# Seven full-array matmuls nobody reads, in each step of a chunked recurrence

## Chip, cores and metric

One of the cores of a Trainium2 chip. The metric is the device time of the whole program in microseconds, the median of several runs.

## What is computed

A one-layer language model tower over 8 sequences of 512 tokens, 256 channels, in fp32: an embedding, a linear-attention layer with 16 heads of 16 channels, and a mixture of 8 experts (two per token) beside a shared one. What matters here is the middle part, a delta rule in chunks of C tokens, which runs as a recurrence over the chunks (here C = 32, the algebra being the same for any chunk):

```
def step(carry, xs):
    W_t, W_avg = carry
    i, Ki, Qi, Vi, Bi = xs
    T = jnp.tril(Bi @ KiT, k=-1)
    inv = jnp.linalg.inv(eyeC + T)
    Ui = inv @ (Vi - Bi @ W_t)
    W_new = W_t + KiT @ Ui
    ...
    W_avg_new = coef1 * W_avg + coef2 * W_t + KiT @ (Ui * w_i)
    O_i = Qi @ W_avg * a + Qi @ W_t * c + T_mat * (Qi @ KiT) @ Ui
```

Then come an rms norm per head, the output projection, the residual, a layer norm and the router's scores.

## The kernel before, in words

The program has three blocks. The first projects and convolves, makes the Gram matrices and the inverses, and stores for each chunk a record in DRAM. The second is the recurrence, the one that is changed. The third routes the tokens and runs the experts.

The recurrence has NT = 32 steps: 16 chunks (`NC_BATCH`) for the first four sequences, then 16 for the last four. Four sequences are processed at once, one in each lane of 32 partitions. A step `s` with `chunk(s) = 0` starts from an empty state and skips the reads; the last chunk skips `grow`. TensorE's order is written out by hand. In step `s` it does:

- `read_k(s)` (L822): minus beta k times the state, into `p_r`; VectorE adds the record's part (`rho_out`, L1014)
- `read_q(s)` (L849): q times the state, into `p_o`
- `route(s-4)` (L905): router scores of an earlier step
- `apply(s)` (L835): the inverse times rho, 64 products of 32x32 by 16 columns, into `p_u`; ScalarE copies it to `u` (L933)
- `turn_o(s-1)` (L880): two transposes
- `grow(s)` (L860): 16 products that add to the state sums `p_w`; VectorE masks them to `state` (L1021)
- `inside(s)` (L870): 64 small products with the masked scores, into `p_o`; its last one counts `o_summed`
- `turn_xn(s-2)` (L896): two transposes into `p_r`
- `project(s-1)` (L887): two products of 256 columns

An fp32 product leaves two MATMUL and two LDWEIGHTS records in the trace, a transpose one of each. VectorE and ScalarE run the same steps in orders of their own (norms, residual, picks), and VectorE also finishes the last inverses in the first ten steps.

SyncE's queue brings the operands. `load_record(s)` loads the 896 KB record of a step into a ring of three (`RING`), and waits until `inside(s-3)` has ended. `load_kq(n)` loads k and q of four steps, 12 DMAs of 128 KB, into one of two buffers `nk`, `qq`; it is issued at once, behind the record of step 4n-1. GpSimd zeroes the `nk` buffers ahead of the recurrence and scales each q group when it has landed (L805). ScalarE's queue stores `xn` and `xnT` of each step.

Of the kernel before, what the change touches and what calls it, by code (L numbers as in the profile page):

```python
# [106 lines left out]
def build(nc, ids, ids_lane, emb, wqkv, wbeta, wout, router, conv_w, qkv_b, bbeta, bout, rms, const, w_in, w_sw, w_out, out,  # L107
# [9 lines left out]
    with ExitStack() as top:  # L117
# [6 lines left out]
        def sem(ctx, name):  # L124
            return ctx.enter_context(nc.semaphore(name))
# [565 lines left out]
        with ExitStack() as ctx:  # L691
            def pair_of(name, shape):
                return [sb(ctx, f"{name}{q}", shape) for q in range(2)]
# [8 lines left out]
            sT = [r[:, AT_SCORES:AT_INVERSE].rearrange("p (h i) -> p h i", h=H) for r in record]  # L702
            xT = [r[:, AT_INVERSE:AT_BV].rearrange("p (h i) -> p h i", h=H) for r in record]
            bv = [r[:, AT_BV:RECORD] for r in record]
            nk = pair_of("nk", [P, GROUP, HQ, P])
            qq = pair_of("qq", [P, GROUP, HQ, P])
            rho = pair_of("rho", [P, D])
            u = pair_of("u", [P, D])
            state = pair_of("state", [P, GROUP, HQ, 4 * DH])
# [15 lines left out]
            best_f = pair_of("best_f", [P, TOP])  # L725

            p_w = ps(ctx, "p_w", [P, GROUP, 2 * D])
            p_r = ps(ctx, "p_r", [P, KH, P])
            p_rf = p_r[:].rearrange("p k l -> p (k l)")
            p_u = ps(ctx, "p_u", [P, D])  # L730
            p_o = ps(ctx, "p_o", [P, D])
            p_x = ps(ctx, "p_turn", [P, KH, P])
            p_xf = p_x[:].rearrange("p k l -> p (k l)")
# [4 lines left out]
            s_qq, s_nk, s_xn_out, s_xnT_out = (  # L738
                [sem(ctx, f"b_{n}{i}") for i in range(2)] for n in ("q_loaded", "k_loaded", "xn_stored", "xnT_stored"))
# [17 lines left out]
            with nc.Block() as block:  # L757
                @block.sync
                def _(sp):
                    for dst, src in ((wout_in[:], wout), (router_sb[:], router), (rms_sb[:], rms)):  # L760
                        sp.dma_start(dst, src).then_inc(s_weights, 16)

                    def load_kq(n):
                        if n >= 2:
                            sp.wait_ge(S["o_summed"], TILES * (n - 1))
                        i = n % 2
                        for f in range(4):
                            sp.dma_start(nk[i][C * f:C * f + DH], kT_dram[n // TILES, n % TILES, f * DH:(f + 1) * DH]).then_inc(s_nk[i], 16)
# [12 lines left out]
                    sp.wait_ge(s_xst, 16 * HP * (B - 2))  # L781
                    for s in range(NT):
                        if s == 6:
                            store_inverse(sp, B - 2)
                        if s == 12:
                            store_inverse(sp, B - 1)
                        if s == NC_BATCH:
                            sp.wait_ge(s_xst, 16 * HP * B)
                        load_record(s)
                        if s == 0:  # L790
                            sp.wait_ge(s_zeroed, 2)
                            load_kq(0)
                        if s % TILES == TILES - 1 and s + 1 < NT:
                            load_kq(s // TILES + 1)

                @block.gpsimd
                def _(pool):
                    for i in range(2):
                        pool.memset(nk[i][:], 0.0).then_inc(s_zeroed, 1)

                    for n in range(NT // TILES):
                        t = n % TILES
                        for b in range(GROUP):
                            pool.wait_ge(s_qq[n % 2], 16 * 8 * (n // 2 + 1))
                            pool.tensor_tensor(qq[n % 2][:, b], qq[n % 2][:, b],  # L805
                                               table("q_scale")[:, t * P:(t + 1) * P].unsqueeze(1).to_broadcast([P, HQ, P]),
                                               ALU.mult).then_inc(S["q_scaled"], 1)

                @block.tensor
                def _(pe):  # L810
                    def read_k(s):
                        if chunk(s) == 0:
                            return
                        n4 = s // TILES
                        pe.wait_ge(s_nk[n4 % 2], 16 * 4 * (n4 // 2 + 1))
                        pe.wait_ge(S["state_ready"], 2 * states(s - 1))
                        if s >= 3:
                            pe.wait_ge(S["xnT_ready"], s - 2)
                        tok = slice(s % TILES * C, s % TILES * C + C)
                        for n in range(HQ):  # L820
                            for b in range(GROUP):
                                ins = pe.matmul(p_rf[lane(b), n * 4 * DH:(n + 1) * 4 * DH], nk[n4 % 2][:, b, n, tok],  # L822
                                                state[s % 2][:, b, n, :], start=(n == 0), stop=True, skip_group_check=True)
                        ins.then_inc(S["r_summed"], 1)

                    def apply(s):
                        pe.wait_ge(s_rec[s % RING], 16 * (s // RING + 1))
                        if chunk(s):
                            pe.wait_ge(S["rho_ready"], reads(s))
                        if s:  # L830
                            pe.wait_ge(S["u_ready"], s)
                        src = rho[s % 2] if chunk(s) else bv[s % RING]
                        for hd in range(H):
                            for b in range(GROUP):
                                ins = pe.matmul(p_u[lane(b), hd * DH:(hd + 1) * DH], xT[s % RING][lane(b), hd, :],  # L835
                                                src[lane(b), hd * DH:(hd + 1) * DH], start=(hd == 0), stop=True, skip_group_check=True)
                        ins.then_inc(S["u_summed"], 1)

                    def read_q(s):
                        if s:  # L840
                            pe.wait_ge(S["o_ready"], s)
                        if chunk(s) == 0:
                            return
                        n4 = s // TILES
                        pe.wait_ge(S["q_scaled"], GROUP * (n4 + 1))
                        tok = slice(s % TILES * C, s % TILES * C + C)
                        for n in range(HQ):
                            for b in range(GROUP):
                                pe.matmul(p_o[lane(b), n * 4 * DH:(n + 1) * 4 * DH], qq[n4 % 2][:, b, n, tok],  # L849
                                          state[s % 2][:, b, n, :], start=(n == 0), stop=False, skip_group_check=True)  # L850

                    def grow(s):
# [56 lines left out]
                    for s in range(NT + 4):  # L909
                        if s < NT:  # L910
                            read_k(s)
                            read_q(s)
                        if s >= 4:
                            route(s - 4)
                        if s < NT:
                            apply(s)
                        if 1 <= s <= NT:
                            turn_o(s - 1)
                        if s < NT:
                            grow(s)  # L920
                            inside(s)
                        if 2 <= s < NT + 2:
                            turn_xn(s - 2)
                        if 1 <= s <= NT:
                            project(s - 1)

                @block.scalar
                def _(act):
                    def u_out(s):
                        act.wait_ge(S["u_summed"], s + 1)  # L930
                        if s >= 2:
                            act.wait_ge(S["o_summed"], s - 1)
                        act.copy(u[s % 2][:], p_u[:]).then_inc(S["u_ready"], 1)  # L933

                    def oT_out(s):
                        act.wait_ge(S["o_turned"], s + 1)
# [29 lines left out]
                    def xnT_out(s):  # L966
                        act.wait_ge(S["xn_turned"], s + 1)
                        if s >= 2:
                            act.wait_ge(s_xnT_out[s % 2], 16 * (s // 2))
                            act.wait_ge(S["scored"], s - 1)  # L970
                        act.copy(xnT[s % 2][:], p_r[:]).then_inc(S["xnT_ready"], 1)

                    def store_xnT(s):
                        act.wait_ge(S["xnT_ready"], s + 1)
# [537 lines left out]
```

## Time and profile before

| | |
|---|---|
| median of 3 runs | 1565.72 us (1561.6 to 1572.38) |
| the profiled execution, own time | 1569.14 us |
| its span, first to last instruction | 1567.3 us |
| mean granted TensorE clock | 0.801 |
| TensorE busy | 1215.7 us, 78% of the span |
| VectorE, ScalarE, GpSimd busy | 766.0, 421.5, 322.0 us |

The profile comes from one execution. A group's busy time is the union of its instructions; "idle before" is how long its engine did nothing just ahead of them, and what ended that. "issue" means that the engine waited for nothing that the profile shows. The granted clock is a share of 2.4 GHz. L12 is line 12 of the kernel.

### The profile page before, as it was taken

The numbers are of one execution on the slowest core, as the hardware profiler recorded it, in microseconds if no ns is written. First come the engines' busy times: TensorE is split into PE (matmuls) and PEld (weight loads), VectorE is DVE, ScalarE is ACT, GpSimd is POOL, SyncE is SP. The second block draws the span as 40 slices with busy tenths as digits, with TensorE's granted clock in tenths as the row PEclk, the third lists the DMA queues.
The fourth block names the chain that finished last, engine by engine and source line by source line (L and its number), as shares of the span: only waits on it lengthen the run. The fifth ranks groups of instructions, "written<-read, shape, count | busy, mean of one in ns | idle before, by whom it ended". The sixth has DMA issues, their size and how long they took to land. (4 is left out here: it accounts for less than half of the span.)

```text
span 1567.3 us, 39283 instructions
## 1 busy us (share of the span) xinstructions
PE 1215.7 (78%) x16670; PEld 844.5 (54%) x16670; DVE 766.0 (49%) x1737; ACT 421.5 (27%) x841; POOL 322.0 (21%) x309
## 2 busy tenths in 40 slices
PE   4745566576562387697778796999999999999997
PEld 2532444443441265576667674555566666666664
DVE  4589999999996256643334345122111111111111
ACT  3542443453451011111111111332122222222221
POOL 3684101000000111001101100664012222222222
PEclk9876787777686556655565655999999999999999
DMA  7633545545546845445452524984122323232222
GB/s 279 194 104 95 144 134 132 142 134 136 134 134 162 187 120 127 110 128 140 121 134 95 133 71 141 335 287 126 48 37 45 48 45 48 45 48 44 46 47 31
DMA packets 165674, 184.74 MB, mean 118 GB/s; under 512 B 80612, under 2 KB 140932, under 8 KB 160640
## 3 DMA queue, kind: packets, MB, share of 16 engines
q1 hardware_dynamic: 131216, 149.68, 33.7%
q0 software_dynamic: 16368, 19.96, 7.3%
q10 hardware_dynamic: 17920, 12.59, 3.0%
q8 instruction: 135, 2.21, 0.6%
q14 instruction: 35, 0.29, 0.1%
HBM read 102.18 MB, written 86.26 MB: 120 GB/s over the span
## 5 line engine op out<-in xcount | busy, mean ns | idle before, releaser
L1417 DVE TENSOR_TENSOR hid_all<-p_s,silu 128x512 f32<-128x512 f32 x103 | 71.2, 692 | 378.5 <-PE p_s L1268 249.7
L1467 POOL DMA_INDIRECT out_h<-y_sb,x_in x71 | 110.7, 1560 | 360.6 <-DVE y_sb L1429 342.8
L1325 ACT ACTIVATE silu<-p_m 128x512 f32<-128x512 f32 x103 | 61.5, 597 | 327.9 <-PE p_m L1261 223.4
L172 DVE TENSOR_TENSOR xt<-xt,prod 128x62 f32<-128x62 f32 (+15 forms) x248 | 143.0, 577 | 4.3
L1283 PE MATMUL p_y<-wo,hid_all 128*128 x568 | 134.4, 380 | 0.8 <-ACT hid_all L1342 0.8
L1261 PE MATMUL p_m<-wi,xT_c 128*128 x284 | 133.5, 593 | 0.5 <-ACT xT_c L1338 0.5
L1268 PE MATMUL p_s<-ws,xT_c 128*128 x284 | 133.6, 593 | 0.0
L169 DVE TENSOR_TENSOR prod<-nx,xt 128x62 f32<-128x62 f32 (+15 forms) x248 | 131.5, 530 | 2.6
L405 PE MATMUL p_p<-xT,wqkv_sb 128*128 128x512 f32 x192 | 105.3, 706 | 12.3 <-ACT xT L504 12.3
L599 DVE SCALAR_TENSOR_TENSOR cv<-raw,conv_sb,cv 128x512 f32<-128x512 f32 x144 | 108.1, 755 | 13.4 <-ACT raw L510 12.4
L1283 PEld LDWEIGHTS p_y<-wo,hid_all 128*128 128x128 f32 x568 | 102.5, 190 | 12.4 <-issue 1.4
L468 PE MATMUL p_g<-kqM,kT 32*32 32x128 f32 x2048 | 53.1, 386 | 70.9 <-DVE sT L678 51.5
L1021 DVE TENSOR_TENSOR state<-p_w,cst_early 128x512 f32<-128x512 f32 x60 | 38.7, 686 | 141.6 <-PE p_w L860 141.6
L805 POOL TENSOR_TENSOR qq<-qq,cst_early 128x512 f32<-128x512 f32 x32 | 34.3, 1104 | 331.8 <-DMA qq<-q_channels_dram 331.8
L468 PEld LDWEIGHTS p_g<-kqM,kT 32*32 32x32 f32 x2048 | 45.7, 138 | 76.3 <-issue 72.8
L870 PE MATMUL p_o<-u,record 32*32 32x16 f32 x4096 | 65.9, 209 | 23.4 <-issue 23.2
L835 PE MATMUL p_u<-rho,record 32*32 32x16 f32 x3840 | 50.1, 192 | 38.7 <-issue 38.7
L405 PEld LDWEIGHTS p_p<-xT,wqkv_sb 128*128 128x128 f32 x192 | 41.0, 228 | 65.7 <-issue 41.9
L870 PEld LDWEIGHTS p_o<-u,record 32*32 32x32 f32 x4096 | 60.4, 149 | 29.5 <-issue 25.1
L1261 PEld LDWEIGHTS p_m<-wi,xT_c 128*128 128x128 f32 x284 | 53.9, 190 | 38.4 <-issue 34.8
L860 PE MATMUL p_w<-u,record 32*128 32x64 f32 x960 | 60.0, 405 | 17.1 <-issue 15.7
L1429 DVE COPY y_sb<-p_y 128x256 f32<-128x256 f32 x71 | 30.2, 425 | 85.5 <-PE p_y L1283 85.5
(141 smaller groups left out, 1991.7 us busy)
## 6 DMA issues: line engine op xcount, KB each, us to landing
record<-step_records_dram SPq DMA_DIRECT2D x32, 896.0 KB, 5.0
slots_in_dram<-h SPq DMA_DIRECT2D x9, 1040.0 KB, 10.0
x_in<-slots_in_dram SPq DMA_DIRECT2D x71, 130.0 KB, 2.1
step_records_dram<-kk SPq DMA_DIRECT2D x32, 256.0 KB
chunk_gram_dram<-ng SPq DMA_DIRECT2D x32, 256.0 KB, 3.4
nx<-chunk_gram_dram SPq DMA_DIRECT2D x8, 1024.0 KB, 4.9
xt<-in_const SPq DMA_DIRECT2D x8, 1024.0 KB, 8.1
step_records_dram<-sT SPq DMA_DIRECT2D x32, 256.0 KB
```

The lines of the kernel that those rows point to most:

```text
L169: ins = dve.tensor_tensor(pr, nx[b % 2][:, m, :, 0:m].rearrange("p e k -> p k e").unsqueeze(3).to_broadcast([P, m, 2, w]), xt[b % 2][:, m, ...
L172: ins = dve.tensor_tensor(kept, kept, pr, ALU.add)
L405: ins = pe.matmul(p_p[n % 2][:], wqkv_sb[:, k, p, m * P:(m + 1) * P], xT[:, k, :], start=(k == 0), stop=(k == KH - 1))
L468: ins = pe.matmul(p_g[c * C:(c + 1) * C, g % 4, t % 2, g // 4, :], kT[r, g // 4, tok], kqM[r, g // 4, :, :, tok].rearrange("p w e i -> p ( ...
L599: ins = dve.scalar_tensor_tensor(cv[:, p, m, :], raw[:, p, m, j:j + L], conv_sb[:, p, m, j:j + 1], cv[:, p, m, :], ALU.mult, ALU.add)
L870: ins = pe.matmul(p_o[lane(b), hd * DH:(hd + 1) * DH], sT[s % RING][lane(b), hd, :], u[s % 2][lane(b), hd * DH:(hd + 1) * DH], start=(chun ...
L1261: ins = pe.matmul(p_m[n % 2][:], xT[s % 2][:, k, :], wi[:, e, k, :], start=(k == 0), stop=(k == KH - 1))
L1268: ins = pe.matmul(p_s[n % 2][:], xT[s % 2][:, k, :], ws[:, e, k, :], start=(k == 0), stop=(k == KH - 1))
L1283: ins = pe.matmul(p_y[s % 2][:, 0, :], hidT[s % 2][:, f * P:(f + 1) * P], wo[:, e, f, :], start=(f == 0), stop=(f == FK - 1))
L1325: act.activation(silu[n % 2][:], p_m[n % 2][:], ACT.Silu).then_inc(S["silu_ready"], 1)
L1417: dve.tensor_tensor(dst, p_s[n % 2][:], silu[n % 2][:], ALU.mult).then_inc(S["hid_ready"], 1)
L1467: pool.indirect_dma_start(token_rows, bass.IndirectOffsetOnAxis(x_in[s % X_IN][:, D:D + 1].bitcast(U32), 0), y_sb[s % 2][:], None, compute ...
```

## The change

- TensorE gets a helper `keep_clock(free)`: one fp32 product of the 128x128 identity with 256 columns of a constant table, written to a part of PSUM that nothing reads. Each step issues it seven times: twice in `apply` ahead of the wait for rho, twice ahead of `grow`, twice ahead of `inside`, once behind `inside`.
- `p_r` and `p_u` become halves of tiles twice as wide; the other halves take these products. In `apply` the wait for `u_ready` moves ahead of the wait for `rho_ready`.
- `nk` and `qq` get three buffers instead of two, with semaphores and zeroing to match.
- `load_kq(n, f)` loads a quarter (one k DMA, two q DMAs), and each step's record is followed by the quarter `s % 4` of the next group, instead of all twelve behind every fourth record. The first group is still loaded at once.

```
-            nk = pair_of("nk", [P, GROUP, HQ, P])
-            qq = pair_of("qq", [P, GROUP, HQ, P])
+            nk = [sb(ctx, f"nk{i}", [P, GROUP, HQ, P]) for i in range(RING)]
+            qq = [sb(ctx, f"qq{i}", [P, GROUP, HQ, P]) for i in range(RING)]
...
-            p_r = ps(ctx, "p_r", [P, KH, P])
-            p_rf = p_r[:].rearrange("p k l -> p (k l)")
-            p_u = ps(ctx, "p_u", [P, D])
+            p_r2 = ps(ctx, "p_r", [P, 2, KH, P])
+            p_r = p_r2[:, 0]
+            p_rf = p_r.rearrange("p k l -> p (k l)")
+            p_u2 = ps(ctx, "p_u", [P, 2, D])
+            p_u = p_u2[:, 0]
...
-                    def load_kq(n):
-                        if n >= 2:
-                            sp.wait_ge(S["o_summed"], TILES * (n - 1))
-                        i = n % 2
-                        for f in range(4):
-                            sp.dma_start(nk[i][C * f:C * f + DH], kT_dram[n // TILES, n % TILES, f * DH:(f + 1) * DH]).then_inc(s_nk[i], 16)
-                        for f in range(4):
-                            for half in range(2):
-                                sp.dma_start(qq[i][C * f + DH * half:C * f + DH * half + DH],
-                                             qT_dram[n // TILES, n % TILES, f * DH:(f + 1) * DH]).then_inc(s_qq[i], 16)
+                    def load_kq(n, f):
+                        i = n % RING
+                        if n >= RING and f == 0:
+                            sp.wait_ge(S["o_summed"], TILES * (n - RING + 1))
+                        sp.dma_start(nk[i][C * f:C * f + DH], kT_dram[n // TILES, n % TILES, f * DH:(f + 1) * DH]).then_inc(s_nk[i], 16)
+                        for half in range(2):
+                            sp.dma_start(qq[i][C * f + DH * half:C * f + DH * half + DH],
+                                         qT_dram[n // TILES, n % TILES, f * DH:(f + 1) * DH]).then_inc(s_qq[i], 16)
...
                         if s == 0:
-                            sp.wait_ge(s_zeroed, 2)
-                            load_kq(0)
-                        if s % TILES == TILES - 1 and s + 1 < NT:
-                            load_kq(s // TILES + 1)
+                            sp.wait_ge(s_zeroed, RING)
+                            for f in range(4):
+                                load_kq(0, f)
+                        if s // TILES + 1 < NT // TILES:
+                            load_kq(s // TILES + 1, s % TILES)
...
+                    def keep_clock(free):
+                        pe.matmul(free, ident, table("to_channels")[:, 0:D], start=True, stop=True, skip_group_check=True)
+
+                    free_r, free_u = p_r2[:, 1].rearrange("p k l -> p (k l)"), p_u2[:, 1]
...
                     def apply(s):
                         pe.wait_ge(s_rec[s % RING], 16 * (s // RING + 1))
+                        if s:
+                            pe.wait_ge(S["u_ready"], s)
+                        keep_clock(free_u)
+                        keep_clock(free_u)
                         if chunk(s):
                             pe.wait_ge(S["rho_ready"], reads(s))
-                        if s:
-                            pe.wait_ge(S["u_ready"], s)
...
                         if s < NT:
+                            keep_clock(free_r)
+                            keep_clock(free_r)
                             grow(s)
+                            keep_clock(free_r)
+                            keep_clock(free_r)
                             inside(s)
+                            keep_clock(free_r)
```

## Rows read from the trace of the kernel before

**Rows 1.** the page: granted clock in 40 slices of the span; the instruction queue (queue, packets, MB, share)

```profile
PEclk9876787777686556655565655999999999999999
...
q8 instruction: 135, 2.21, 0.6%
```

**Rows 2.** windows, the recurrence: us; busy per engine; PEclk, DMA share, GB/s

```profile
535.00:952.00 417.00, 328.64 (x11270) 277.23 (x11267) 199.37 (x633) 62.76 (x185) 30.52 (x29) 0.60 0.45 117
```

**Rows 3.** TensorE's timeline, a step at 1.2 GHz: start, us, names, count

```profile
686.83 0.69 PE L880 MATMUL p_turn<-cst,o_n 128*128 128x128 f32 x2
687.44 1.99 PE L860 MATMUL p_w<-u,record 32*128 32x64 f32 x32
689.36 2.21 PE L870 MATMUL p_o<-u,record 32*32 32x16 f32 x128
...
691.98 1.92 PE L887 MATMUL p_turn<-wout_sb,oT 128*128 128x256 f32 x4
693.82 1.08 PE L822 MATMUL p_r<-state,nk 128*32 128x64 f32 x32
694.68 1.08 PE L849 MATMUL p_o<-state,qq 128*32 128x64 f32 x32
695.69 1.02 PE L905 MATMUL p_turn<-router_sb,xnT 128*128 128x8 f32 x4
696.64 2.11 PE L835 MATMUL p_u<-rho,record 32*32 32x16 f32 x128
698.68 0.69 PE L880 MATMUL p_turn<-cst,o_n 128*128 128x128 f32 x2
```

**Rows 4.** TensorE's timeline, where the clock is 2.4 GHz

```profile
804.85 1.12 PE L860 MATMUL p_w<-u,record 32*128 32x64 f32 x32
...
864.12 0.62 PE L849 MATMUL p_o<-state,qq 128*32 128x64 f32 x32
...
865.22 1.39 PE L835 MATMUL p_u<-rho,record 32*32 32x16 f32 x128
...
932.29 0.65 PE L822 MATMUL p_r<-state,nk 128*32 128x64 f32 x32
...
948.30 1.03 PE L870 MATMUL p_o<-u,record 32*32 32x16 f32 x101
```

**Rows 5.** TensorE's timeline, the turns of steps 1 and 31

```profile
542.66 0.69 PE L880 MATMUL p_turn<-cst,o_n 128*128 128x128 f32 x2
...
947.73 0.44 PE L880 MATMUL p_turn<-cst,o_n 128*128 128x128 f32 x2
```

**Rows 6.** TensorE's timeline around holes in the recurrence

```profile
588.02 0.92 PE L870 MATMUL p_o<-u,record 32*32 32x16 f32 x51
...
631.38 1.49 PE L860 MATMUL p_w<-u,record 32*128 32x64 f32 x29 [1.36 <-issue]
...
635.39 0.61 PE L870 MATMUL p_o<-u,record 32*32 32x16 f32 x29 [1.03 <-issue]
...
770.74 0.61 PE L870 MATMUL p_o<-u,record 32*32 32x16 f32 x28 [0.83 <-issue]
...
778.08 1.25 PE L835 MATMUL p_u<-rho,record 32*32 32x16 f32 x105 [1.75 <-issue]
...
784.97 0.39 PE L870 MATMUL p_o<-u,record 32*32 32x16 f32 x12 [0.65 <-issue]
...
791.62 0.96 PE L835 MATMUL p_u<-rho,record 32*32 32x16 f32 x89 [1.31 <-issue]
```

**Rows 7.** DMA issues of the recurrence: KB each, median us to landing

```profile
record<-step_records_dram SPq DMA_DIRECT2D x29, 896.0 KB, 4.8
qq<-q_channels_dram SPq DMA_DIRECT2D x56, 128.0 KB, 8.4
```

**Rows 8.** groups by line, 1010 to 1560 us: xcount | busy us, mean ns

```profile
L1243 PE MATMUL p_y<-wo,hid_all 128*128 128x256 f32 x224 | 49.5, 379 | 0.0
```

**Rows 9.** timeline, GpSimd ahead of the recurrence

```profile
512.22 3.54 POOL L799 MEMSET nk<- 128x2048 f32 x2 [263.98 <-POOLq L282]
```

More of the change, by code:

```diff
@@ L737, in build @@
             s_rec = [sem(ctx, f"b_record_loaded{i}") for i in range(RING)]
-            s_qq, s_nk, s_xn_out, s_xnT_out = (
-                [sem(ctx, f"b_{n}{i}") for i in range(2)] for n in ("q_loaded", "k_loaded", "xn_stored", "xnT_stored"))
+            s_qq, s_nk = ([sem(ctx, f"b_{n}{i}") for i in range(RING)] for n in ("q_loaded", "k_loaded"))
+            s_xn_out, s_xnT_out = ([sem(ctx, f"b_{n}{i}") for i in range(2)] for n in ("xn_stored", "xnT_stored"))
             S = {n: sem(ctx, "b_" + n) for n in (
@@ L790, in _ @@
                         if s == 0:
-                            sp.wait_ge(s_zeroed, 2)
-                            load_kq(0)
-                        if s % TILES == TILES - 1 and s + 1 < NT:
-                            load_kq(s // TILES + 1)
+                            sp.wait_ge(s_zeroed, RING)
[3 more added lines that the diff above has]
+                            load_kq(s // TILES + 1, s % TILES)
                 @block.gpsimd
                 def _(pool):
-                    for i in range(2):
+                    for i in range(RING):
                         pool.memset(nk[i][:], 0.0).then_inc(s_zeroed, 1)
@@ L803, in _ @@
                         for b in range(GROUP):
-                            pool.wait_ge(s_qq[n % 2], 16 * 8 * (n // 2 + 1))
-                            pool.tensor_tensor(qq[n % 2][:, b], qq[n % 2][:, b],
+                            pool.wait_ge(s_qq[n % RING], 16 * 8 * (n // RING + 1))
+                            pool.tensor_tensor(qq[n % RING][:, b], qq[n % RING][:, b],
                                                table("q_scale")[:, t * P:(t + 1) * P].unsqueeze(1).to_broadcast([P, HQ, P]),
@@ L814, in read_k @@
                         n4 = s // TILES
-                        pe.wait_ge(s_nk[n4 % 2], 16 * 4 * (n4 // 2 + 1))
+                        pe.wait_ge(s_nk[n4 % RING], 16 * 4 * (n4 // RING + 1))
                         pe.wait_ge(S["state_ready"], 2 * states(s - 1))
@@ L821, in read_k @@
                             for b in range(GROUP):
-                                ins = pe.matmul(p_rf[lane(b), n * 4 * DH:(n + 1) * 4 * DH], nk[n4 % 2][:, b, n, tok],
+                                ins = pe.matmul(p_rf[lane(b), n * 4 * DH:(n + 1) * 4 * DH], nk[n4 % RING][:, b, n, tok],
                                                 state[s % 2][:, b, n, :], start=(n == 0), stop=True, skip_group_check=True)
@@ L848, in read_q @@
                             for b in range(GROUP):
-                                pe.matmul(p_o[lane(b), n * 4 * DH:(n + 1) * 4 * DH], qq[n4 % 2][:, b, n, tok],
+                                pe.matmul(p_o[lane(b), n * 4 * DH:(n + 1) * 4 * DH], qq[n4 % RING][:, b, n, tok],
                                           state[s % 2][:, b, n, :], start=(n == 0), stop=False, skip_group_check=True)
@@ L932, in u_out @@
                             act.wait_ge(S["o_summed"], s - 1)
-                        act.copy(u[s % 2][:], p_u[:]).then_inc(S["u_ready"], 1)
+                        act.copy(u[s % 2][:], p_u).then_inc(S["u_ready"], 1)
                     def oT_out(s):
@@ L970, in xnT_out @@
                             act.wait_ge(S["scored"], s - 1)
-                        act.copy(xnT[s % 2][:], p_r[:]).then_inc(S["xnT_ready"], 1)
+                        act.copy(xnT[s % 2][:], p_r).then_inc(S["xnT_ready"], 1)
                     def store_xnT(s):
```

## The prediction, made before the changed kernel ran

> **What bounds the kernel now.** I began with the page's second part, for the clock: TensorE's granted clock is near full in the expert stage and between 0.5 and 0.7 in the slices of the recurrence [rows 1]. Then the windows: the recurrence runs from about 535 to 952 us, TensorE is busy in 328.64 of 417 us, the mean granted clock is 0.60, no other engine is busy for half the time [rows 2]. The clock has two levels, 1.2 and 2.4 GHz, so 0.60 means that a fifth of this stretch ran at 2.4. Then TensorE's timeline. A step without a hole takes 11.85 us at 1.2 GHz (turn to turn, 686.83 to 698.68), and TensorE is busy in all of it: nothing that another engine does ends last [rows 3]. At 2.4 GHz the same pieces take about half [rows 4].
>
> But over 30 steps, from the turn of step 1 to that of step 31, it is 405.07 us, 13.50 a step [rows 5]. The difference is holes in the middle of a run of equal matmuls, put down to "issue". They are not spread at random. Each MATMUL has one LDWEIGHTS beside it. From the start at 631.38 to that at 635.39 there are 29 matmuls of L860 and 99 of L870 (128 less the 29 left), 128 in all, so 256 instructions [rows 6]. From 770.74 (28 of L870 left) to 784.97 (12 left) the hole came 16 matmuls, 32 instructions, later in the step: three times 256 is 768, so a step has 736 instructions (364 matmuls with their loads by [rows 3] and the rest of the step, and 8 waits). And the queue named "instruction" moves 2.21 MB in 135 packets, 16 KB each [rows 1]. So TensorE's program comes by DMA in blocks of 256 instructions, and where a block isn't there yet TensorE stands. I call the places **cuts**.
>
> What a block costs, from cut to cut where a hole ends the interval: 4.01 us (631.38 to 635.39); 6.89 for two (778.08 to 784.97), 3.45 each; five such pairs in the stretch give 3.45 to 3.85. Where the cut lies within the last 29 matmuls of L870 it is 7.34 (770.74 to 778.08) and 6.65 (784.97 to 791.62); five such give a mean of 7.06, a sixth, in front of the twelve loads of k and q, 8.56 [rows 6]. Cuts with 45 and more matmuls of L870 left show none of this. The end of L870 releases the next record load, 896 KB [rows 7]: a fetch asked for just then lands behind it. With one cut in that place a triple of cuts takes 7.06 + 2 x 3.67 = 14.4 us (770.74 to 784.97 took 14.23); with none it takes 11.85 as above.
>
> The Trainium skill, "Runtime: NRT & Kernel Launch", section "Instruction fetch mechanics", names the 16 KiB blocks of 256 instructions, but says that crossing into the next is mostly hidden because dispatch is slower than the refill. The spacing agrees; that it is hidden does not, by the holes above.
>
> **The change, part by part.**
>
> *Fillers.* One call is two MATMULs and two LDWEIGHTS (two calls at L887 are x4). At 2.4 GHz a matmul of this shape takes 49.5 / 224 = 0.22 us [rows 8], the call 0.44, seven 3.1. At 1.2 GHz the four of L887 take 1.91 [rows 3], the call 0.95, seven 6.7. Of the two ahead of `grow`, 0.3 us lies in the wait for u behind the turn (0.62 from L880 to L860, for two transposes of 0.3). The pair in `apply` waits for nothing new: its record came a step before, and u_ready of that count was awaited by the last `inside`; rho is ready before the route matmuls end, so this pair covers nothing of that.
>
> *Work of a step at 2.4 GHz.* Rows overlap by 0.08 us, which I take off: L822 0.57, L849 0.54, L835 1.31, L860 1.04, L870 0.95 x 128/101 = 1.2 [rows 4]; route 0.5, the turns 0.3 each, L887 0.95 (halves of [rows 3]). That is 6.7, with fillers 9.8. At 1.2 GHz it is 11.85 + 6.7 - 0.3 = 18.2.
>
> *What the fillers do to the clock.* It rises behind the 256-column matmuls of L887 and falls behind the 32x32 ones: L887 ran at 1.2 in nearly every step, and what follows it, L849 and L835, at 2.4 in about half [rows 3, 4]. Fillers stand at both sides of each run of small matmuls, so I expect 0.75 to 0.9 in place of 0.60, not 1.0, since a hole in the first third of `apply` follows (below). A price for that: a run between cuts that falls to 1.2 costs 0.4 to 1.6 us more than the fetch. I take 0.3 a step; its bounds are 0 and 1.1 (a third of the runs).
>
> *Where the cuts go.* This is the step that decides. Seven calls are 28 instructions, and the number of waits that need an instruction of their own stays at 8 (the three of `apply` take one before; after, two ahead of the first filler take one and rho's rides on a matmul), so a step has 764, and a cut moves 4 instructions, two matmuls, per step instead of 32: the cuts nearly stand still. Where? In step 4 of before the cut is behind 51 matmuls of L870 (588.02) [rows 6], with one wait at 103. The change puts 4 x 28 + 24 = 136 instructions ahead of it: 103 + 256 - 136 = 223 of 256, 17 matmuls before the end. In step 17 (28 left, so 200) it puts 500 ahead: 212, 22 left. From there two later per step. So from about step 2 on, in every step, one cut is in the last 25 matmuls of `inside` or just behind it, where the fetch meets the record load. The others are then 28 matmuls into L835 and two thirds into L860.
>
> *The sum.* Work at 2.4 between the cuts: to the first (rest of L870, one filler, turn, project, reads, route, two fillers, 28 of L835) 4.7 us against a fetch of 7.06; to the second 3.0 against 3.67; to the third 2.3 against 3.67. The fetch is late in all three, so the triple is 14.4 us. The 30 steps have 21,860 instructions now (30 x 736, less some 220 that chunks 15 and 0 and the first steps leave out) and 840 more after, 22,700, 29.6 triples of 768: 426 us, and 0.3 x 30 for the clock, 435. Against 405: **+30 us**. In one sentence: the clock's gain is worth nothing where TensorE waits for its program, and the change lengthens the program and pins its worst place.
>
> *Loads.* Twelve loads in one burst every fourth step become three behind each record load. The holes of 5 us behind the bursts (seven, with their second holes some 43 us) go; that saving is already in the above, since every triple is costed at the record load's price and not at 8.56. Three loads more lengthen each step's transfer; the fetch, asked for at the record's start, need not wait for them, but if it does a triple has 8.56 + 7.34 = 15.9, which is the upper bound. The loads land in 8.4 us [rows 7] and the last of a group is issued some three steps before its first use, with about 4 us of scaling on GpSimd: hidden. On SP, three issues behind a record's delay nothing, as the next wait is a step long. The third memset is 1.77 us more [rows 9] before the first k load, while TensorE stands at the first cut anyway: 0, at most 2. The wider PSUM tiles add no instruction; reading one half while the other is written isn't in this trace as such, and I take 0, with 0.1 us a step on either side at most, a fraction of the 0.4 us that such a read takes.
>
> The profiled execution took 1569.14 us (span 1567.3), 3.4 over the median of 1565.72. 1569 + 30 = 1599 for it, so **1596** for the median.
>
> **Rivals.**
>
> *The fetch does not meet the load* (faster). If the cut comes more than some 45 matmuls before the end of L870, or the request gets in front of the load's first packets, a triple is 4.7 + 2 x 3.67 = 12.0: 29.6 x 12.0 = 355, with 9 for the clock 364, 41 less: 1525; with this in two thirds of the steps, 1540 to 1550. For it: at 2.4 GHz 17 matmuls are only 0.16 us, and the margin between 29 and 45 is not wide. Against it: all six cuts with at most 29 left were late, the twelve-left as much as the 28-left.
>
> *The program is never late* (faster): then the fillers' clock counts in full, 30 x (13.50 - 9.8) = 111 less, 1455. The holes of [rows 6] speak against it. This is what the Trainium skill's section named above would give.
>
> *Too little is gained or lost*: half the steps late by the record load, 13.2 a triple and the clock's 9: 400 against 405, 1552 to 1575.
>
> *The clock does not hold* (slower): the hole of 2.4 us ahead of the second part of `apply`, among small matmuls, drops it each time and the fillers run at 1.2. At 18.2 a step: 30 x 4.7 = 141 more, 1707; in a third of the steps (10 x 18.2 + 20 x 14.4 = 470), 1631. Against: the rise comes within one L887 block, and the change has several such.
>
> **How the numbers follow.** The forecast case 0.55 (1580 to 1630, from 0 and 1.1 a step for the clock, and partly 15.9 a triple); fetch escapes 0.20; never late 0.04; little changes 0.11; clock fails 0.10. The range that leaves out the far ends of the escapes and of the clock's failure is 1538 to 1632. Faster by over 1% (about what a measurement of this kernel can tell from none): 0.20 + 0.04 and a little of the third's low end, 0.26; within 1%: 0.14; slower: 0.60.
>
> **What the changed profile would show.** Right: TensorE's timeline from 535 us on with holes in L835 at x28 or so, again and again at nearly the same count, moving by two matmuls a step; 14 to 15 us from turn to turn; a granted clock of 0.75 and more in this stretch; no hole over 5 us every fourth step. Wrong: steps of 12 us with L835 unsplit (the fetch escapes), of 10 us (no limit by the program), or fillers of 0.95 us each and a clock of 0.6. What would make the prediction wrong first is the counting of instructions: an offset of 60 changes the case.

## The result, and the profile after

| | before | after |
|---|---|---|
| median of 10 runs each, in turn | 1570.61 us (1561.6 to 1576.77) | 1638.55 us (1629.7 to 1647.15) |
| ratio after / before | | 1.0438 (95% interval 1.0404 to 1.0471) |
| profiled execution: span, mean granted clock | 1567.3 us, 0.801 | 1636.8 us, 0.844 |

Slower by 68 us. The forecast of 1596 had the sign right and less than half of the size, and its range ended 6.5 us short.

Read first where the time went. From the turn of step 1 to that of step 31, before took 405.07 us, 13.50 a step [rows 5]. In TensorE's timeline of after the same turns, and the last full steps, are:

```profile
544.73 0.69 PE L888 MATMUL p_turn<-cst,o_n 128*128 128x128 f32 x2
...
996.41 0.44 PE L888 MATMUL p_turn<-cst,o_n 128*128 128x128 f32 x2
...
1007.49 0.44 PE L888 MATMUL p_turn<-cst,o_n 128*128 128x128 f32 x2
...
1018.59 0.44 PE L888 MATMUL p_turn<-cst,o_n 128*128 128x128 f32 x2
```

That is 473.86 us, 15.80 a step: 2.30 x 30 = 68.8, against 69.5 for the two spans. All of it lies in these 30 steps. The last two steps, which have no loads beside them, take 11.1 each, nearly five less than the mean.

The page of after, its window from 550 to 950 us, and then a window over the 30 steps, of before and of after:

```profile
PEclk9966787787765577777787889799999999999999
...
q8 instruction: 139, 2.28, 0.6%
...
record<-step_records_dram SPq DMA_DIRECT2D x32, 896.0 KB, 6.1
```
```profile
550.00:950.00 400.00, 326.81 (x9132) 256.19 (x9133) 158.51 (x508) 47.80 (x144) 29.69 (x28) 0.76 0.42 102
...
542.70:947.70 405.00, 320.30 (x10818) 269.81 (x10814) 193.28 (x619) 59.73 (x179) 30.12 (x28) 0.60 0.45 117
544.70:1018.60 473.90, 391.81 (x11243) 307.15 (x11235) 189.54 (x619) 59.29 (x179) 29.69 (x28) 0.77 0.40 100
```

The clock did what the fillers are made for: 0.76 in the recurrence against 0.60 [rows 2]. The program is four blocks longer (139 packets against 135 [rows 1]). The record takes 6.1 us to land against 4.8 [rows 7].

The last two lines hold something that the times alone hide. TensorE stands still for 84.7 us of the 30 steps before, and for 82.1 after: the holes did not grow in sum. What grew is its busy time, from 320.3 to 391.8 us. The fillers below are 151.8 of that, and all other work of TensorE takes 240.0 where it took 320.3. So the higher clock gave back 80 us, and the fillers took 152.

TensorE's timeline of after, over a step and a half. A cut is the place where a block of 256 instructions ends; where the next block is late, the timeline has a hole, marked "issue":

```profile
637.23 0.30 PE L878 MATMUL p_o<-u,record 32*32 32x16 f32 x13 [1.15 <-issue]
...
638.22 1.03 PE L895 MATMUL p_turn<-wout_sb,oT 128*128 128x256 f32 x4
...
641.44 1.11 PE L813 MATMUL p_u<-cst_early,cst 128*128 128x256 f32 x4
642.48 0.44 PE L843 MATMUL p_u<-rho,record 32*32 32x16 f32 x32
645.77 1.48 PE L843 MATMUL p_u<-rho,record 32*32 32x16 f32 x96 [2.85 <-issue]
647.17 0.69 PE L888 MATMUL p_turn<-cst,o_n 128*128 128x128 f32 x2
647.65 1.91 PE L813 MATMUL p_r<-cst_early,cst 128*128 128x256 f32 x4
649.50 1.99 PE L868 MATMUL p_w<-u,record 32*128 32x64 f32 x32
651.41 2.08 PE L813 MATMUL p_r<-cst_early,cst 128*128 128x256 f32 x4
...
661.33 0.48 PE L843 MATMUL p_u<-rho,record 32*32 32x16 f32 x34
665.05 0.97 PE L843 MATMUL p_u<-rho,record 32*32 32x16 f32 x94 [3.24 <-issue]
```

The cut is 13 matmuls before the end of `inside` (L878), and the next one 32 into `apply` (L843), one step later 34. Elsewhere in the first half of the recurrence it is 28 (at 610.54), 36 (676.93), 40 (715.13) and 44 (748.23): nearly pinned, two matmuls later in each step. From the cut in `inside` to the next it is longer than it was before: 645.77 - 637.23 = 8.54. Ahead of that hole the fillers run at 2.4 GHz (1.11 for the four of 641.44); behind it the fillers, and `grow` between them, run at 1.2 (1.91, 1.99, 2.08).

Not every step has such a hole. The block was late at 37 of the 89 or so cuts of these steps, in `apply` in 13 of 30. Between the next turns there is none at all, and the step still took 15.92 us, with most of its matmuls at 1.2 GHz (four fillers in 2.08):

```profile
683.45 0.69 PE L888 MATMUL p_turn<-cst,o_n 128*128 128x128 f32 x2
...
687.69 2.08 PE L813 MATMUL p_r<-cst_early,cst 128*128 128x256 f32 x4
...
698.18 1.26 PE L843 MATMUL p_u<-rho,record 32*32 32x16 f32 x128
699.37 0.44 PE L888 MATMUL p_turn<-cst,o_n 128*128 128x128 f32 x2
```

What the fetch competes with, from SyncE's timeline and from the DMA view of the same 8.6 us:

```profile
637.58 0.34 SPq L778 DMA_DIRECT2D record<-step_records_dram  x1
637.96 0.43 SPq L769 DMA_DIRECT2D nk<-beta_k_channels_dram  x1
638.43 0.88 SPq L771 DMA_DIRECT2D qq<-q_channels_dram  x2
```
```profile
q1 hardware_dynamic: 240, 1.31, 61.2%
...
q8 instruction: 1, 0.02, 1.4%
```

Four loads, 1280 KB, are issued within 1.8 us of the end of `inside` (637.53), and the one packet of the program in this stretch, for which TensorE waits, has 1.31 MB of them beside it. No wait of TensorE in the 30 steps ends with a load of data: 80.1 us are put down to "issue" and 1.7 to VectorE.

### The profile page after: what moved, and what is told of

Read it like the earlier page. It is cut to its first block and busy times, and to the rows that moved or that the text cites. A ratio compares the mean times of both kernels' runs of the same rounds, so it can differ in the third digit from the quotient of the medians.

```text
span 1636.8 us, 40180 instructions
## 1 busy us (share of the span) xinstructions
PE 1294.7 (79%) x17118; PEld 887.3 (54%) x17118; DVE 764.2 (47%) x1737; ACT 421.0 (26%) x841; POOL 323.6 (20%) x310
## 5 line engine op out<-in xcount | busy, mean ns | idle before, releaser
L1480 POOL DMA_INDIRECT out_h<-y_sb,x_in x71 | 110.7, 1560 | 360.8 <-DVE y_sb L1442 338.3
L813 PE MATMUL p_r<-cst_early,cst 128*128 128x256 f32 x320 | 126.5, 525 | 1.7 <-issue 1.6
L843 PE MATMUL p_u<-rho,record 32*32 32x16 f32 x3840 | 46.5, 188 | 48.2 <-issue 48.2
L813 PEld LDWEIGHTS p_r<-cst_early,cst 128*128 128x128 f32 x320 | 71.7, 252 | 13.6 <-issue 2.7
L405 PEld LDWEIGHTS p_p<-xT,wqkv_sb 128*128 128x128 f32 x192 | 40.0, 223 | 64.2 <-issue 40.1
L843 PEld LDWEIGHTS p_u<-rho,record 32*32 32x32 f32 x3840 | 42.0, 117 | 60.0 <-issue 59.8
L1470 POOL DMA_INDIRECT slots_in_dram<-rows,slot_of x64 | 62.1, 971 | 44.8 <-ACT rows L1346 31.8
```

Of the source, the lines that this page charges most:

```text
L405: ins = pe.matmul(p_p[n % 2][:], wqkv_sb[:, k, p, m * P:(m + 1) * P], xT[:, k, :], start=(k == 0), stop=(k == KH - 1))
L813: pe.matmul(free, ident, table("to_channels")[:, 0:D], start=True, stop=True, skip_group_check=True)
L1480: pool.indirect_dma_start(token_rows, bass.IndirectOffsetOnAxis(x_in[s % X_IN][:, D:D + 1].bitcast(U32), 0), y_sb[s % 2][:], None, compute ...
```

## The experiments

Each ran beside the kernel before on the same chip (medians 1570.91, 1570.72 and 1570.15 in the three groups). "A step" is the mean over the 30 steps; the clock is that of 550 to 950 us, which in the shortest kernels reaches past these steps (without fillers and late loads they end at 899 us, and the clock over the steps alone is 0.61).

| | us | ratio (95%) | a step, us | clock |
|---|---|---|---|---|
| before / after | 1570.61 / 1638.55 | 1.0438 | 13.50 / 15.80 | 0.60 / 0.76 |
| fillers alone, loads in bursts | 1622.03 | 1.0343 (1.0304 to 1.0382) | 15.34 | 0.77 |
| loads spread alone, no fillers | 1585.18 | 1.0104 (1.0067 to 1.0141) | 14.13 | 0.59 |
| both, fillers of 32x32 by 16 columns | 1633.08 | 1.0387 (1.0359 to 1.0416) | 15.81 | 0.58 |
| fillers alone, 25 small products ahead | 1601.10 | 1.0191 (1.0141 to 1.0241) | 14.49 | 0.82 |
| after, no late loads | 1561.38 | 0.9949 (0.9927 to 0.9971) | 13.23 | 0.90 |
| after, late loads of the record alone | 1589.35 | 1.0131 (1.0083 to 1.0179) | 14.22 | 0.85 |
| loads paced, no fillers | 1551.09 | 0.9874 (0.9812 to 0.9936) | 12.65 | 0.58 |
| loads paced, fillers | 1585.76 | 1.0105 (1.0049 to 1.0161) | 14.00 | 0.88 |
| no fillers, no late loads | 1522.92 | 0.9711 (0.9689 to 0.9733) | 11.94 | 0.63 |
| small fillers, no late loads | 1550.36 | 0.9893 (0.9869 to 0.9917) | 12.57 | 0.61 |
| cuts pinned in the middle of `inside` | 1579.90 | 1.0066 (1.0046 to 1.0085) | 13.78 | 0.58 |
| cuts pinned near its end | 1635.03 | 1.0417 (1.0396 to 1.0439) | 15.75 | 0.56 |

### The change taken apart

**Fillers alone.** The loads go back to all twelve behind every fourth record; the three buffers stay. The core of it:

```
...
-                        if s // TILES + 1 < NT // TILES:
-                            load_kq(s // TILES + 1, s % TILES)
+                        if s % TILES == TILES - 1 and s + 1 < NT:
+                            load_kq(s // TILES + 1)
...
```

> The changed kernel with the loads as before: all seven fillers, but the twelve loads of k and q in one burst behind every fourth record (three buffers kept). My theory after the result: the program's fetch meets the loads in most steps, because the cuts are pinned near the end of inside, and it then waits for everything that was issued, record and three quarter loads: 9 to 10 us from cut to cut in the changed kernel's trace, against 7.06 behind a record alone. With the quarters away from three steps in four the interval falls to about 7.1 there, the lowered clock behind a 3 us hole is rarer, and I expect 1585 to 1610 us. Rival, the fillers' own work at a lowered clock is the whole cost and the loads don't matter: 1630 to 1645 us, as the changed kernel.

1622.03: 51 over before and 16.5 under after, above the band expected.

**Loads spread alone.** The seven calls of `keep_clock` are taken out.

> The changed kernel without any filler: only the loads are spread and three buffers kept. My theory (a longer transfer in every step makes each late fetch later, but the cuts drift by 32 instructions a step as before and meet it in some steps only): 1575 to 1600 us. Rival, the loads don't matter: 1564 to 1576 us, as before. Second rival, spreading takes away the 5 us holes and is a gain: under 1560 us.

1585.18, 14 over before, in the band. Spreading the loads costs 14 without fillers and 16.5 with them. The bursts' long holes every fourth step are gone, but `apply` alone has 16 holes of 2.6 to 5.0 us in the 30 steps, where before had four; its holes take 71.9 us against 40.0.

**Fillers with little work.** The same 28 instructions and all else as in after, but each product has 16 columns of a 32x32 part in place of 256 of the whole array:

```
-                        pe.matmul(free, ident, table("to_channels")[:, 0:D], start=True, stop=True, skip_group_check=True)
+                        pe.matmul(free[0:C, 0:DH], ident[0:C, 0:C], table("to_channels")[0:C, 0:DH], start=True, stop=True, skip_group_check=True)
```

> The changed kernel with each of the seven fillers replaced by a product of 32x32 by 16 columns, so that their instructions (28 a step) and the pinned cuts stay, and their work (under 0.1 us each) and their effect on the clock go. My theory: the pinned cut meets record and quarters in every step, 9.5 + 2 x 3.7 = 16.9 us a triple, 1640 to 1670 us, as slow as the changed kernel or slower. Rival, the fillers' work and the clock are the cost: 1565 to 1585 us, as before.

1633.08, just under the band of the theory and 48 over what its rival gives at most. The windows and the timeline of this kernel (the columns as above):

```profile
550.00:950.00 400.00, 292.17 (x9157) 248.52 (x9161) 160.78 (x511) 48.69 (x146) 29.68 (x28) 0.58 0.43 103
```
```profile
638.14 0.35 PE L878 MATMUL p_o<-u,record 32*32 32x16 f32 x11 [1.16 <-issue]
...
647.14 1.48 PE L843 MATMUL p_u<-rho,record 32*32 32x16 f32 x96 [3.87 <-issue]
...
654.58 0.34 PE L878 MATMUL p_o<-u,record 32*32 32x16 f32 x10 [1.12 <-issue]
...
663.42 1.47 PE L843 MATMUL p_u<-rho,record 32*32 32x16 f32 x94 [3.35 <-issue]
```

The clock is 0.58, a little under the 0.60 of before, the cuts are where they are in after, within two matmuls, and from cut to cut it is 9.00 and 8.84. So the step is as long as in after with little filler work in it (40.1 us of busy time in the groups, as even a small matmul counts 0.2 us): 28 instructions more, and where they put the cuts, are enough for the whole loss. In after, TensorE spends 151.8 us of the recurrence in fillers (groups by line, 545 to 1018 us):

```profile
L813 PE MATMUL p_r<-cst_early,cst 128*128 128x256 f32 x300 | 118.5, 524 | 1.7 <-issue 1.6
...
L813 PE MATMUL p_u<-cst_early,cst 128*128 128x256 f32 x120 | 33.3, 400 | 0.0
```

and is 5 us slower, which the two intervals do not tell from nothing. The ledger over the 30 steps says how that comes out even: of the 112 us more in fillers, some 39 fill what would be holes (TensorE stands still for 121.0 us with small fillers and 82.1 in after), and 73 are given back by its other work at the higher clock (312.9 against 240.0).

### Moving the cuts

**25 small products ahead.** Fillers alone, with 25 small products once, ahead of the recurrence, so that every cut comes 100 instructions, 50 matmuls, earlier in its step.

```
+                    for _ in range(25):
+                        free = free_r
+                        pe.matmul(free[0:C, 0:DH], ident[0:C, 0:C], table("to_channels")[0:C, 0:DH], start=True, stop=True, skip_group_check=True)
```

> As e1_fillers_only, with 25 products of 32x32 by 16 columns (100 instructions, about 1 us in all) once ahead of the recurrence, so that the pinned cut stands some 65 matmuls before the end of inside instead of 17. My theory: the fetch is then ahead of the record load in three steps of four, these steps take 11.5 to 12.5 us, and the whole is 1520 to 1555 us, faster than before. Rival (the place of the cut doesn't matter, only how much has to be fetched and computed): within 1% of e1_fillers_only.

1601.10, the median of four runs; without the highest, 1620.44, it is 1596.12. That is 21 to 26 less than without the small products, but far from the band: a miss. The timeline shows what I had left out.

```profile
648.75 1.15 PE L844 MATMUL p_u<-rho,record 32*32 32x16 f32 x115
654.50 0.40 PE L844 MATMUL p_u<-rho,record 32*32 32x16 f32 x13 [4.61 <-issue]
...
661.72 0.66 PE L879 MATMUL p_o<-u,record 32*32 32x16 f32 x56 [1.15 <-issue]
```

The cut in `inside` (56 left) is clear of the load, but the one behind it now lies in `read_q`, some 3 us after the load began, and its block (due 13 matmuls before the end of `apply`) meets the rest of the transfer, a burst in this case. The load takes 5 to 6 us of each step, and three cuts a step leave few places for it.

### Taking the loads away

**No late loads.** After's program for TensorE to the instruction, but the records from step 3 on and k and q from the fourth group on are not loaded, and GpSimd does not scale those groups: the steps compute with the old contents of the buffers, so the output is not the reference's. In the load of the record:

```
...
                         if s >= RING:
-                            sp.wait_ge(S["o_summed"], s - RING + 1)
+                            return
...
```

> The changed kernel, leaving out the record loads from step 3 on and the k and q loads from the fourth group on (and their scaling): the recurrence then computes on stale operands, with the same instructions on TensorE. My theory (the program's fetch is late because it meets these loads): no interval from cut to cut over about 4.2 us, every step as the changed kernel's last two, which have no load beside them, 11.1 us; 30 x (15.8 - 11.1) = 141 less, about 1500 us. Rival (the fetch is slow by itself, or the fillers' work at a lowered clock is the cost): still above 1600 us.

1561.38, 77 under after, so most of what is lost hangs on the loads; but 60 over what I expected. The clock is 0.90, and yet:

```profile
550.00:950.00 400.00, 348.07 (x11371) 273.91 (x11371) 188.39 (x619) 59.45 (x180) 8.47 (x8) 0.90 0.12 31
```
```profile
637.76 0.45 PE L868 MATMUL p_w<-u,record 32*128 32x64 f32 x7 [0.34 <-issue]
...
641.50 0.30 PE L878 MATMUL p_o<-u,record 32*32 32x16 f32 x11 [1.14 <-issue]
...
655.15 0.26 PE L878 MATMUL p_o<-u,record 32*32 32x16 f32 x9 [1.13 <-issue]
...
669.04 0.30 PE L878 MATMUL p_o<-u,record 32*32 32x16 f32 x7 [1.12 <-issue]
```

Even with no load beside it the block is 1.1 us late at its cut in `inside`. From the cut in `grow` (637.76) to that in `inside` (641.50) it is 3.74 us, what a fetch took alone in before too (3.45 to 4.01), and at 2.4 GHz the work between them takes less.

**The record's late loads alone.** The quarters of k and q are left out from the fourth group on (again not the reference's output).

> The changed kernel, leaving out only the k and q loads from the fourth group on (stale k and q after that): each step from the eighth on loads the record alone. My theory: the interval from the pinned cut near the end of inside falls from 9.5 to about 7.1 us, the triple to about 14.4, some 15 us a step with the clock, 1595 to 1620 us. Rival (only the record load matters, the quarters don't): 1630 to 1645 us, as the changed kernel.

1589.35, 6 under the band. The records add 28 to the kernel without loads and the quarters 49 more, so the three loads of 128 KB, on top of the one of 896 KB, cost more than that one did. From the cut in `inside` to the one in `apply` it is 6.88 here:

```profile
646.33 0.30 PE L878 MATMUL p_o<-u,record 32*32 32x16 f32 x11 [1.13 <-issue]
...
653.21 0.97 PE L843 MATMUL p_u<-rho,record 32*32 32x16 f32 x94 [1.33 <-issue]
```

Twelve such intervals with a hole at both ends, from 618.91 us on, take 6.3 to 7.2 us, a mean of 6.62. The record lands in 4.7 us.

**No fillers, no late loads.** The same loads left out, and the seven calls; and the same with small fillers.

> As e5_no_late_loads (record loads from step 3 and k and q loads from the fourth group left out, stale operands), but without fillers: 736 instructions a step. The steps then take the work at 1.2 GHz, 11.85 us, or less where the clock rises: 1510 to 1525 us. Against e5_no_late_loads (1561) this prices the fillers where no load is in the way. Rival (fillers cost nothing by themselves): within 10 us of e5_no_late_loads.

> As e5_no_late_loads, but each filler a product of 32x32 by 16 columns: the 28 instructions stay, their work and their effect on the clock go. If the fillers' work behind holes at a lowered clock makes the difference between e5 and e9, this is within 10 us of e9 (1510 to 1535). If it is the 28 instructions more, 3.8% of 405 us, and the pinned cuts, it is 15 us or more above e9.

1522.92, in its band, and 1550.36. Without loads, then, seven small fillers a step, by their 28 instructions and the cuts that these pin, cost 27 us, and full ones 11 more (1561.38), for all of the clock that they bring. Loads cost the kernel before 48 us (1571 against 1523) and after 77, or 83 with small fillers (1633 against 1550): beyond their own price, the change raises that of the loads by 29 to 35, about 15 of it by spreading them.

### Pacing the loads

**Loads paced, without and with fillers.** The record goes in four parts, each behind another event of the step, with one load of k or q behind each of the last three. The core of it:

```
+                        for part in range(4):
+                            if s >= RING and part == 1:
+                                sp.wait_ge(S["out_projected"], s - RING)
+                            if s >= RING and part == 2:
+                                sp.wait_ge(S["u_summed"], s - RING + 2)
+                            if s >= RING and part == 3:
+                                sp.wait_ge(S["w_summed"], states(s - RING + 1))
+                            sp.dma_start(record[s % RING][part * C:(part + 1) * C], step_dram[chunk(s), b + part]
+                                         ).then_inc(s_rec[s % RING], 16)
+                            if part and s and n < NT // TILES:
+                                load_kq(n, s % TILES, part - 1)
```

> No fillers; the record of a step is loaded in four quarters of 224 KB, each behind another event of the step (end of inside, of project, of apply, of grow), with one of the three k and q loads behind each of the last three. Nothing is left out. My theory: wherever a cut falls, its fetch waits for at most 1.7 us of queued loads, so an interval is 3.7 to 5.4 us in place of 7 to 10, a step 12 to 12.7 us, and the whole 1525 to 1550 us, faster than before. Rival (loads in pieces keep a queue busy at all times, so that more fetches are late by a little): within 1% of before.

> As e7_paced_no_fillers, with the seven fillers of the change. My theory: 764 instructions a step at 4.0 to 4.5 us per 256, 12 to 13.4 us a step, the work at 2.4 GHz being 9.8; so within 15 us of e7_paced_no_fillers, and 60 to 100 us below the changed kernel, 1535 to 1575 us. Rival (the fillers' own cost is what the change lost): 40 us or more above e7_paced_no_fillers.

1551.09 is 1 us over its band, and the fastest kernel of the study that computes everything, 1.3% under before. From 700 to 735 us its holes are between 1.7 and 2.75 us, where the bursts of before made holes of 5; the clock is still 0.58:

```profile
706.63 0.56 PE L853 MATMUL p_u<-rho,record 32*32 32x16 f32 x26 [1.71 <-issue]
...
720.12 0.32 PE L853 MATMUL p_u<-rho,record 32*32 32x16 f32 x10 [2.03 <-issue]
```

With fillers it is 1585.76, 35 more where I had at most 15: a miss. It is about what the kernels without loads show, 38 (1523 to 1561), of which the small fillers alone make 27.

### The same instructions, the cut in two places

Both kernels have the loads in bursts. Eight small fillers a step make it 768 instructions, three blocks to the instruction, so that the cuts stand still. 48 small products in step 16 keep them there when the second half begins. The two kernels differ in one number, the small products that run once ahead of the recurrence: 16 put a cut behind 143 of the 256 instructions of `inside`, 57 behind 235.

```
-                    for _ in range(16):
+                    for _ in range(57):
```

> Small fillers (32x32 by 16 columns), eight a step, so that a step has 768 instructions and the cuts stand still; loads in bursts as before; 16 small products once ahead of the recurrence and 48 in step 16 set the place: in inside at 143 of 256 instructions, 56 matmuls before the end, in nearly all steps. My theory: the fetch is asked for before the record load is released and the next one after it has passed, so three steps in four take 12 to 12.5 us and the fourth, with the burst of twelve, 16 to 17: 13.3 on average, 1555 to 1575 us. Rival (the place doesn't matter): the same as e12_cuts_meet.

> The same kernel as e11_cuts_clear but for 57 small products ahead of the recurrence in place of 16 (0.5 us more in all): the cut stands in inside at 235 of 256, 10 matmuls before the end. My theory: it meets the record load in every step, 7.06 + 2 x 3.7 = 14.4 us, and more at the bursts, 15 on average: 1600 to 1625 us, 40 us or more above e11_cuts_clear. Rival: the same as e11_cuts_clear within 6 us.

1579.90 and 1635.03: 41 small products, once, are worth 55 us; both are some 5 and 10 us above their bands. TensorE's timelines, first with the cut in the middle, then near the end:

```profile
801.01 0.40 PE L844 MATMUL p_u<-rho,record 32*32 32x16 f32 x12 [1.79 <-issue]
...
813.22 0.30 PE L844 MATMUL p_u<-rho,record 32*32 32x16 f32 x12 [0.89 <-issue]
...
829.91 0.40 PE L844 MATMUL p_u<-rho,record 32*32 32x16 f32 x12 [4.45 <-issue]
...
843.66 0.30 PE L844 MATMUL p_u<-rho,record 32*32 32x16 f32 x12 [1.27 <-issue]
```
```profile
809.84 0.34 PE L879 MATMUL p_o<-u,record 32*32 32x16 f32 x9 [0.86 <-issue]
...
817.15 1.47 PE L844 MATMUL p_u<-rho,record 32*32 32x16 f32 x94 [0.81 <-issue]
...
852.53 0.34 PE L879 MATMUL p_o<-u,record 32*32 32x16 f32 x9 [1.14 <-issue]
...
861.76 1.47 PE L844 MATMUL p_u<-rho,record 32*32 32x16 f32 x94 [3.52 <-issue]
```

At "x12" and at "x9" and "x94" the splits come back at the same matmul in every step. With the cut near the end the next block is there after 7.31 (809.84 to 817.15) and, in the step that issues the burst of k and q, 9.23 us. All three cuts moved at once, so the 55 is the worth of the whole pattern, not of the one cut in `inside`.

## Why the prediction was wrong in size and right in kind

**Right.** That TensorE waits for its program: with the late loads gone, and TensorE's instructions the same, the kernel without fillers is 48 us faster than before and the one with them 77 faster than after. That a step has 764 instructions and the cuts move by two matmuls, from x28 of `apply` on: x28, x32, x34, x36, x40, x44. That the clock rises to 0.75 to 0.9: 0.76. That this gains nothing: 1633 with a clock of 0.58, 1638.5 with 0.76. That the new memset costs at most 2: the first turn comes 2.07 us later (544.73 against 542.66), and outside the 30 steps the spans differ by 0.7 in all.

**The step that failed** is in the part on the loads: "the fetch, asked for at the record's start, need not wait for them", by which the three loads more stand in the sum at nothing. They cost 49 us. In the profile of after six steps with the cut near the end of `inside` have their next one at 8.54, 10.01, 9.90, 8.86, 10.73 and 9.61 us, a mean of 9.61, where the sum has 7.06. The kernel with the record's late loads alone is the one the sum describes. There the same interval is 6.62, the 30 steps took 426.49 us where the sum has 435, and the whole 1589.35 against 1596; the quarters, gone from its later steps, are the 49 us above it. The text gave 15.9 a triple for this as its upper bound, and 473.86 / 29.6 is 16.0. That this fits so well is partly luck: 9.61 is the mean of the six intervals with a hole at both ends, and with 2 x 3.67 it would make 17.0. With it fell the sentence that the bursts' saving is "already in the above": spreading costs 14 us where the kernel has no fillers, and 16.5 where it has.

**The second term** is the clock's 0.3 a step, and with it "late in all three": it was late at 37 cuts of about 89. The rival in which the clock doesn't hold named the mechanism (the hole in `apply` drops it and the fillers behind run at 1.2), and it is what the timeline shows behind the hole of 2.85 us at 645.77: 647.65 to 653.42 in the lines above. It is no rival but a consequence of the first: longer waits, lower clock. From no late loads to the record's to all of them, the clock goes 0.90, 0.85, 0.76. Of the 47 us between the 30 steps of the last two, 21 are holes (TensorE stands still for 60.7 and 82.1 us) and 26 are busy time (365.8 and 391.8), by the window over after's steps above and this one of the kernel with the record's late loads alone:

```profile
542.70:969.20 426.50, 365.79 (x11239) 286.64 (x11235) 190.43 (x619) 59.19 (x179) 9.36 (x8) 0.84 0.31 93
```

All 47 come of the quarters, the only thing in which the two kernels differ; that the clock falls because the holes are longer is read from the timeline, and no run tries it alone. A full case of it (1707) didn't come.

**What fell of the rivals.** "The fetch does not meet the load" would be 1525 to 1550; its nearest trial, the cut held in the middle of `inside`, gave 1579.90, since another cut, in `read_q`, then meets what is left of the transfer, as in the trial with 25 products. "The program is never late" (1455) is refuted even without loads: holes of 1.1 us at a clock of 0.90. The Trainium skill, "Runtime: NRT & Kernel Launch", section "Instruction fetch mechanics", has the crossing of a block as mostly hidden. Here the trace disagrees: with no late loads beside it the crossing still cost 1.1 us at the cut in `inside` (641.50, 655.15, 669.04).

**What the range lacked.** Its two sides were nearly equal (405 against 435), and the range came from the bounds of a single term. The term with the least evidence, three loads that no trace of before had in that place, should have been taken nearer to 8.56, the only row with k and q loads behind a record. With 15.9 a triple the sum is 1569 + 66 + 9 = 1644 for the profiled execution, which took 1638.58.

## What to carry to other kernels

In a long unrolled loop, count the instructions of a pass and find where the blocks of the program end in it: splits of equal matmuls at "issue" that come back every 256 instructions show it. Work that only keeps the clock up is paid in instructions first; a trial with the same instructions and hardly any work in them tells in one run which of the two counts. Look at busy and idle time apart: here the idle time stayed the same, and only that trial showed that the fillers had filled holes that their own instructions made. Large loads issued at one point of each pass delay the program's own fetch: split and pace them (1.3% here) before adding anything to the stream.

## What the runs showed that I had not expected

- 41 products of 32x32 by 16 columns, run once ahead of a loop of 32 steps, made the kernel 55 us slower. A change of a few instructions anywhere ahead can move a time by more than the edit under trial.
- Three loads of 128 KB behind the record raise its landing from 4.8 [rows 7] (4.7 with the late quarters left out) to 6.1 us and cost 49 us in all; the record's own 28.
- Without late loads, and without any filler, a step takes 11.94 us, at a clock of 0.61; a step without a hole took 11.85 at 1.2 GHz [rows 3]. Holes remain in it, so what the clock gives and what the fetch takes by itself seem to about cancel; no run parts them. The loads' whole price in the kernel before is 48 us, 1.6 a step.
